# A Mamba, experts and attention block on one core: row loads issued ahead of stores, exponentials ahead of copies, the gate from x

## The chip, the cores and the metric

The kernel runs on one core of one Trainium2 chip. A core has TensorE (PE, with its weight loads as PEld), VectorE (DVE), ScalarE (ACT), GpSimd (POOL) and SyncE (SP); SP and POOL issue nearly all transfers here. The metric is the device time of one execution in microseconds, the median of several runs. Lower is better.

## The reference, cut to what matters

The input x is 4 x 256 x 256, so 1024 tokens of width 256; there is a context of 4 x 256 x 128 beside it. Eight residual blocks follow each other, each as x + tanh(g) * block(layernorm(x)).

```
x += tanh(g) * mamba(context, z=layernorm(x))        # 256 channels x 16 states, y * silu(z)
x += tanh(g) * ternary_swiglu(layernorm(x))          # dense, 704 wide
x += tanh(g) * attention(layernorm(x), context)      # 16 heads of 128
x += tanh(g) * experts(layernorm(x))                 # 16 experts, 4 a token, and a shared one
x += tanh(g) * attention(layernorm(x), context)      # 16 heads of 16, two key sets (240 and 16 keys)
x += tanh(g) * experts(layernorm(x))                 # 8 experts, 2 a token
x += tanh(g) * quantised_swiglu(layernorm(x), ...)   # int8-like linear layers
x  = x + tanh(g) * mixture_of_depths(layernorm(x))   # 64 of 256 tokens each
# in mamba:
dt = softplus(dt_low @ W + b);  dA = exp(dt * -exp(A_log))
state = state * dA + (dt * u) * B;  y = sum(state * C) + D * u;  out = y * silu(z)
```

The softplus is computed as max(v, 0) + log(1 + exp(-|v|)) with the rounding of 1 + e made up for by a remainder. All is in f32, but for the products that spread B and C over the channels, which are in bf16 pieces.

## The kernel before, in words

The program is written per engine by hand: each engine's function issues its instructions in order, and semaphore waits join them. The order of work is set by this and by two helpers. A part of a stage that runs beside another is a generator, and a loop advances it by `step()` once or twice in each of its steps; `later(n, part)` lets n of those steps pass first, `both` advances several parts at once. Constants such as KEYS, QUERIES and OVER say after how many steps a part begins or goes on.

**Mamba** (`mamba_*`, lines 356 to 775). A prelude computes convolution, projection and softplus for the first half of the tokens. Then come 32 units, `for s in range(UNITS)`, 16 states for each of two halves of the tokens. In each unit ACT copies the spread B and C and computes exp(dt A) into PSUM (`dA`, line 610), DVE multiplies dt u by B (`dBu`, line 728) and runs the scan (line 735) for two chunks of channels, POOL multiplies the state by C (`HC`, line 418) and PE adds up over states. In odd units one of the two dBu products is POOL's (line 410). Work for the second half lies beside: convolutions on PE in units 0 to 3, silus and the gate on ACT in unit 4 (lines 556 and 617, with their table loads), softplus in units 8 to 11 (`relu`, `plus_one`, `remainder`, `softplus` on DVE, `magnitude`, `exponential`, `logarithm` on ACT). `norm_dve` (line 246) normalises x on DVE: eight tiles for the gate in units 0 and 1, four for the dense layer in unit 21.

**Sorted experts** (class Sorted, lines 1296 to 1890). Tokens are sorted by expert into 31 tiles of 128 rows for each half, scattered by POOL into the DRAM buffer `tokens`. A tile's rows are loaded in pairs by SP (`sorted_rows_sp`, line 1402) into a ring of six row buffers, three pairs, turned by PE (line 1638), pushed through gate, up and down products (lines 1654 and 1668), copied out by DVE (line 1760) and stored in pairs by SP (`sorted_results_sp`, line 1411) from a ring of four. SP's order:

```
    for i in range(ahead):
        sorted_rows_sp(k, m, 0, i)
    for g in range(2 * pairs):
        sorted_results_sp(k, m, *divmod(g, pairs))
        if g + ahead < 2 * pairs:
            sorted_rows_sp(k, m, *divmod(g + ahead, pairs))
```

with ahead = 4. `steps_of` (line 1611) runs the steps and beside them the shared expert, the head of the second half (scatters by POOL included), and the keys and queries of the second attention (`attention2_keys_*`, `attention2_queries_*`, transposes at line 2374). `combined_*` gathers the four results of a token back (POOL) and adds them (DVE). `last()` starts the second attention.

**Second attention** (lines 2200 to 2870). 32 steps, each two heads of one batch of 256 tokens. A step is: scores on PE (line 2311), maxima and negation on DVE (`a2_maxima_dve`, lines 2344 to 2350), four exponentials and one over the small key set on ACT (`a2_exponentials_act`, lines 2330 and 2332), transposes on PE (line 2669), copies of the transposed halves on ACT (line 2757) and DVE (line 2820), and the product with V on PE (line 2687) one step later. Beside it run the second half of the combining, of keys and of queries, and the head of the next experts.

**After it** the last three blocks run from 917 us on; they are not touched.

Of the kernel before, what the change touches and what calls it, by code (L numbers as in the profile page):

```python
# [46 lines left out]
    "softplus_a": ("U", "low", "gate", "abs", "sp_exp", "ln", "A_exp"), "rounded_a": ("q_xround", "q_wround", "q_xq_a", "q_wq_a"),  # L47
# [3 lines left out]
    "vector_steps": ("a2_newton", "a2_root", "A", "conv_w", "relu", "sp_1", "split", "bc3", "DT", "DU", "a2_KT", "a2_Qb", "a2_xc", "a2_cen",  # L51
# [5 lines left out]
                   "sets", "skip_w", "e_steps", "e_zeros"),  # L57
# [192 lines left out]
def turn_pe(k, tag, h, banks):  # L250
# [3 lines left out]
    for j in range(HT):  # L254
        t = HT * h + j
        k.pe.wait_ge(*k.s.at("xn", tag, t))
# [132 lines left out]
def mamba_pool(k, m):  # L389
# [7 lines left out]
    for c in range(m.NI):  # L397
        nc.gpsimd.tensor_scalar(m.skip[:, c, :], k.ident[:, :], k.col("Dp", c), None,
                                ALU.mult).then_inc(*tick("skip_w", c))
    pool.wait_ge(*at("sel", 1))  # L400
    nc.gpsimd.tensor_copy(m.sel, m.row.unsqueeze(2).broadcast_to([P, n, P])).then_inc(*tick("sel", 2))
    for h in range(2):
        deviation_pool(k, "m", h)
    for s in range(m.UNITS):
        if s + 1 < m.UNITS and shared_out(s + 1):
            pool.wait_ge(*at("Bs", s + 1))
            pool.wait_ge(*at("DU", (s + 1) // m.NSTATE))
# [12 lines left out]
        if s == 20:  # L420
            deviation_pool(k, "d", 0)
    pool.wait_ge(*at("tg"))
# [10 lines left out]
def mamba_pe(k, m):  # L433
# [73 lines left out]
    for s in range(m.UNITS):  # L507
# [8 lines left out]
        if s == 0:  # L516
            pe.wait_ge(*at("cp_in1"))
            pe.wait_ge(*at("relu", 0, 0))
# [3 lines left out]
        elif s == 2:  # L522
            pe.wait_ge(*at("relu", 0, 1))
# [7 lines left out]
        elif s == 12:  # L531
            for c in range(NI):
                pe.wait_ge(*at("relu", 1, c))
# [4 lines left out]
        elif s == 22:  # L538
            k.free[4], k.free[5] = [("x_m", 0)], [("x_m", 1)]
            turn_pe(k, "d", 0, (4, 5))  # L540
# [9 lines left out]
def mamba_act(k, m):  # L550
# [14 lines left out]
    def magnitude(h):  # L565
        for c in range(NI):
            act.wait_ge(*at("dt_ps", h, c))
            if h:
                act.wait_ge(*at("sp_v", 0))
            nc.scalar.activation(m.E[:, c, :], bank[m.bank_dt[h][c]], ACT.Abs,  # L570
                                 bias=k.col("dt_b", c)).then_inc(*tick("abs", h, c))

    def exponential(h):
        act.wait_ge(*at("abs", h, 1))
        nc.scalar.activation(m.E, m.E, ACT.Exp, scale=-1.0).then_inc(*tick("sp_exp", h))

    def logarithm(h):
        act.wait_ge(*at("sp_1", h))
        nc.scalar.activation(m.DU[:, h], m.DT[:, h], ACT.Ln).then_inc(*tick("ln", h))
# [3 lines left out]
    for c in range(NI):  # L583
        silu(0, c)
    low(0)
    magnitude(0)
    exponential(0)
# [3 lines left out]
    logarithm(0)  # L591
# [41 lines left out]
def mamba_dve(k, m):  # L633
# [80 lines left out]
    for c in range(NI):  # L714
        relu(0, c)
# [3105 lines left out]
```

## Time and profile before

| | us |
|---|---|
| median of three runs | 1123.99 |
| lowest and highest run | 1120.36, 1125.01 |
| the profiled execution | 1122.85 |
| its span | 1121.5 |
| PE busy in the span | 940.6 (84%) |
| DVE busy | 732.9 (65%) |
| ACT busy | 519.5 (46%) |
| POOL busy | 302.6 (27%) |

An engine is busy while an instruction runs on it; issuing and waiting are not counted. The span runs from the first to the last instruction of the profile; the execution's own time is 1.35 us longer. By stages the span divides at 31.7 (the prelude ends), 169.5 (Mamba ends), 576 (the sorted experts begin), 735 (the second attention begins) and 917 us (its successor). In a row of the timeline, what stands in brackets is the engine's idle time before the instruction and what ended it.

### The profile page before, as it was taken

The numbers are of one execution on the slowest core, as the hardware profiler recorded it, in microseconds if no ns is written. First come the engines' busy times: TensorE is split into PE (matmuls) and PEld (weight loads), VectorE is DVE, ScalarE is ACT, GpSimd is POOL, SyncE is SP. The second block draws the span as 40 slices with busy tenths as digits, with TensorE's granted clock in tenths as the row PEclk, the third lists the DMA queues.
The fourth block names the chain that finished last, engine by engine and source line by source line (L and its number), as shares of the span: only waits on it lengthen the run. The fifth ranks groups of instructions, "written<-read, shape, count | busy, mean of one in ns | idle before, by whom it ended". The sixth has DMA issues, their size and how long they took to land.

```text
span 1121.5 us, 14900 instructions
## 1 busy us (share of the span) xinstructions
PE 940.6 (84%) x4834; PEld 673.0 (60%) x4834; DVE 732.9 (65%) x1864; ACT 519.5 (46%) x1330; POOL 302.6 (27%) x281
## 2 busy tenths in 40 slices
PE   5666679999999999999998888886678888986646
PEld 2222233578999998888977656753445555543445
DVE  5989994336666667777756425669677755567653
ACT  3575461136666666556643323354356542132331
POOL 3477792121111112154103305144112100011110
PEclk9898899999999999999999999998899899989678
DMA  8500001011101154022004425321000003211100
GB/s 306 214 1 0 0 1 47 1 31 41 43 30 43 43 209 158 30 89 79 22 11 155 128 94 183 119 81 49 28 1 1 2 1 136 85 43 36 62 19 19
DMA packets 28356, 73.96 MB, mean 66 GB/s; under 512 B 4076, under 2 KB 5366, under 8 KB 27640
## 3 DMA queue, kind: packets, MB, share of 16 engines
q1 hardware_dynamic: 24344, 63.28, 16.3%
q0 software_dynamic: 3072, 8.39, 2.3%
q10 hardware_dynamic: 864, 1.34, 0.3%
q8 instruction: 40, 0.66, 0.2%
q14 instruction: 36, 0.29, 0.1%
HBM read 50.98 MB, written 22.02 MB: 65 GB/s over the span
## 4 chain that ended last, share of the span: by engine, by line
PE 60%; DVE 15%; DMA 4%; ACT 3%; issue 3%; POOL 1%; SPq 0%; DVEq 0%; POOLq 0%
PE psum L946 5%; PE psum L2049 5%; PE psum L1138 5%; PE psum L1149 5%; PE psum L1118 4%; DMA arena<-tokens 4%; PE psum L807 4%; PE psum L1654 4%; PE psum L949 3%; PE psum L1129 2%; PE psum L970 2%; PE psum L818 2%; DVE arena L2345 2%; PE psum L2068 2%; ACT arena L2330 1%
## 5 line engine op out<-in xcount | busy, mean ns | idle before, releaser
L1028 POOL TENSOR_TENSOR arena<-arena,mhalf 128x8 f32<-128x8 f32 x32 | 54.0, 1687 | 247.3 <-DVE arena L1013 247.3
L1250 DVE SCALAR_TENSOR_TENSOR X<-psum,arena,X 128x256 f32<-128x256 f32 x128 | 55.9, 478 | 65.8 <-PE psum L1149 65.7
L418 POOL TENSOR_TENSOR arena<-arena 128x512 f32<-128x512 f32 x64 | 83.2, 1326 | 6.7 <-DVE arena L735 4.6
L735 DVE TENSOR_TENSOR_SCAN arena<-psum,arena 128x512 f32<-128x512 f32 x64 | 74.6, 1207 | 3.3 <-ACT psum L610 1.8
L1192 ACT ACTIVATE arena<-psum,arena 128x256 f32<-128x256 f32 x128 | 60.0, 477 | 34.7 <-DVE arena L1229 32.3
L1760 DVE COPY arena<-psum 128x256 f32<-128x256 f32 x62 | 26.2, 423 | 71.3 <-PE psum L1668 71.1
L481 PE MATMUL psum<-arena,ident 128*128 128x512 f32 x128 | 70.5, 674 | 1.1 <-POOL arena L418 0.8
L2330 ACT ACTIVATE arena<-psum,arena 128x240 f32<-128x240 f32 x128 | 57.4, 464 | 24.8 <-DVE arena L2350 20.7
L1654 PE MATMUL psum<-arena 128*128 x248 | 66.3, 391 | 2.6 <-DVE arena L1749 2.2
L1149 PE MATMUL psum<-arena 128*128 128x256 f32 x256 | 65.9, 380 | 1.2 <-DVE X L1250 1.1
L1138 PE MATMUL psum<-arena 128*128 128x256 f32 x256 | 65.8, 380 | 0.0
L1118 PE MATMUL psum<-arena 128*128 128x256 f32 x256 | 65.8, 380 | 0.0
L946 PEld LDWEIGHTS psum<-arena,xT 128*128 128x128 f32 x512 | 61.9, 192 | 1.4
L946 PE MATMUL psum<-arena,xT 128*128 128x128 f32 x512 | 62.3, 275 | 0.0
L239 POOL TENSOR_TENSOR rstd<-rstd,mhalf 128x4 f32<-128x4 f32 x16 | 16.3, 1019 | 169.6 <-DVE rstd L232 169.5
L2049 PE MATMUL psum<-xT,arena 128*128 128x512 f32 x128 | 60.7, 615 | 1.3 <-ACT arena L3102 1.2
L475 PE MATMUL psum<-arena 96*128 96x512 bf16 x64 | 21.2, 416 | 43.3 <-DVE arena L728 43.2
L984 ACT ACTIVATE arena<-psum 128x512 f32<-128x512 f32 x64 | 38.3, 598 | 34.8 <-PE psum L946 17.8
L2669 PE MATMUL psum<-ident,arena 128*128 128x128 f32 x256 | 37.4, 291 | 19.5 <-ACT arena L2332 17.5
L1204 ACT COPY arena<-psum 128x512 f32<-128x512 f32 x64 | 37.6, 588 | 33.6 <-PE psum L1129 33.5
L1118 PEld LDWEIGHTS psum<-arena 128*128 128x128 f32 x256 | 48.2, 190 | 6.6 <-issue 0.3
L1149 PEld LDWEIGHTS psum<-arena 128*128 128x128 f32 x256 | 46.3, 190 | 7.0 <-issue 1.4
(348 smaller groups left out, 2282.2 us busy)
## 6 DMA issues: line engine op xcount, KB each, us to landing
arena<-in_w SPq DMA_DIRECT2D x32, 384.0 KB, 3.0
tokens<-arena SPq DMA_DIRECT2D x2, 4096.0 KB, 22.9
arena<-tokens SPq DMA_DIRECT2D x32, 256.0 KB, 3.1
results<-arena SPq DMA_DIRECT2D x32, 256.0 KB, 2.0
arena<-in_moe SPq DMA_DIRECT2D x17, 384.0 KB, 3.0
arena<-in_moe SPq DMA_DIRECT2D x4, 1536.0 KB, 13.3
arena<-in_w SPq DMA_DIRECT2D x2, 1024.0 KB, 6.0
arena<-in_gu SPq DMA_DIRECT2D x1, 1280.0 KB, 5.9
```

The source lines that it names most:

```text
L418: nc.gpsimd.tensor_tensor(m.HC[:, v, :], m.Hs[:, v, :], m.Cs[:, s % 2, :], ALU.mult).then_inc(*tick("HC", s, c))
L481: nc.tensor.matmul(bank[m.bank_Y[h][c]], k.ident[:, :], m.HC[:, 2 * (s % 2) + c, :], start=False, stop=n == NSTATE - 1).then_inc(*tick("y_ ...
L735: nc.vector.tensor_tensor_scan(m.Hs[:, 2 * (s % 2) + c, :], bank[m.bank_dA[c]], input_of(m, s, c), 0.0, ALU.mult, ALU.add).then_inc(*tick( ...
L946: mm = nc.tensor.matmul(bank[b][:, j * P:(j + 1) * P], k.xT[:, c, t * P:(t + 1) * P], m.W[:, p, c * P:(c + 1) * P], start=c == 0, stop=c = ...
L1118: mm = nc.tensor.matmul(bank[w][:, j * S:(j + 1) * S], m.Q[:, N % 2, i * S + j * P:i * S + (j + 1) * P], m.K[:, N % 2, i * S:(i + 1) * S], ...
L1138: mm = nc.tensor.matmul(bank[4][:, 0:S], m.ctok[:, 2 * m.batch(u) + c, :], m.PT[:, u % 2, c, :], start=c == 0, stop=c == 1)
L1149: mm = nc.tensor.matmul(bank[5][:, j * D:(j + 1) * D], m.Z[:, u % 2, j * P:(j + 1) * P], m.M[:, h, :], start=True, stop=True)
L1192: e = nc.scalar.activation(m.Pr[:, w, j, :], bank[w][:, j * S:(j + 1) * S], ACT.Exp, bias=m.nb[:, w, j:j + 1], scale=m.SCALE, accum_out=m. ...
L1250: a = nc.vector.scalar_tensor_tensor(k.X[:, t, :], bank[5][:, j * D:(j + 1) * D], m.ri[:, u % 4, j:j + 1], k.X[:, t, :], ALU.mult, ALU.add)
L1654: mm = nc.tensor.matmul(bank[b][:, 0:D], m.xgT[:, n % 2, c, :], m.W[:, bass.ds(place + c * D, D)], start=c == 0, stop=c == DC - 1)
L2049: mm = nc.tensor.matmul(bank[b], m.W[:, slot, which, c * P:(c + 1) * P], k.xT[:, c, cols], start=c == 0, stop=c == DC - 1)
L2330: nc.scalar.activation(pr[:, a, 0:KM], v[:, a, 0:KM], ACT.Exp, bias=m.nb[:, u, a:a + 1], scale=m.SCALE, accum_out=m.sums[:, a % 2, places[ ...
```

## The change: what it does

**Mamba.** The normalised x is no longer written for the gate. ACT computes the gate of each tile as Silu(rstd * x + shift), where shift is -mean * rstd, made by POOL: five tiles between the two silus of the prelude, two behind them, the last in unit 5. All eight tiles' statistics are done at once, POOL's power is on 128x8. Relu moves from DVE to ACT (`rectified`), the softplus works by chunk of channels, one table set with both exponential and logarithm is loaded ahead (twice in all), silus, last gate tile and tanh form one block in unit 5 ahead of its exponentials. The softplus of the second half spreads over units 8 to 14. The dense layer's norm moves from DVE (unit 21) to ACT (units 21 and 22) with a shift by POOL, and its transposes from unit 22 to 24.

**Sorted experts.** SP issues the rows of pair g + 4 ahead of the store of pair g. From the 54th step on two steps of the beside work are taken for each tile. `last()` moves behind the work of its step on ACT and DVE, and PE and DVE start two steps of the second attention there. The waits that pace scatters and gathers change, and the constants: keys begin at 17 and not 18 and pass to their transposes after 12 steps and not 9, queries begin at 22 and not 19 and pass after 12 and not 9.

**Second attention.** ACT issues the exponentials of step s + 1 ahead of its copy of step s. PE computes the scores of step s + 2 behind the transposes of step s (before: of s + 1 ahead of them), DVE the maxima of step s + 2 behind its copy of step s (before: of s + 1 at the start). Two beside steps are taken for the first 12 steps and not 11; the combining of the second half begins after 7 and not 5, keys after 2 and not 1 (POOL's part 11 and not 9), queries after 14 and not 12.

```diff
+    pool.wait_ge(*at("var", "m"))
+    nc.gpsimd.tensor_tensor(k.rstd[:, :], k.rstd[:, :], k.mhalf[:, 0:NT], ALU.pow).then_inc(*tick("rstd", "m"))
+    pool.wait_ge(*at("rstd", "m"))
+    nc.gpsimd.tensor_tensor(k.shift[:, :], k.shift[:, :], k.rstd[:, :], ALU.mult).then_inc(*tick("shift_p", "m"))
     pool.wait_ge(*at("sel", 1))
     nc.gpsimd.tensor_copy(m.sel, m.row.unsqueeze(2).broadcast_to([P, n, P])).then_inc(*tick("sel", 2))
-    for h in range(2):
-        deviation_pool(k, "m", h)
...
             deviation_pool(k, "d", 0)
+            pool.wait_ge(*at("rstd", "d", 0))
+            nc.gpsimd.tensor_tensor(k.shift[:, 0:HT], k.shift[:, 0:HT], k.rstd[:, 0:HT], ALU.mult).then_inc(
+                *tick("shift_p", "d", 0))
...
             k.free[4], k.free[5] = [("x_m", 0)], [("x_m", 1)]
-            turn_pe(k, "d", 0, (4, 5))
+            turn_pe(k, "d", 0, (4, 5), "xn_a")
...
+    def gate(tiles):
+        act.wait_ge(*at("shift_p", "m"))
+        for t in tiles:
+            a = nc.scalar.activation(m.gate[:, t, :], k.X[:, t, :], ACT.Silu, scale=k.rstd[:, t:t + 1],
+                                     bias=k.shift[:, t:t + 1])
+        if t == NT - 1:
+            a.then_inc(*tick("gate"))
...
+    def rectified(h, c):
+        nc.scalar.activation(m.V[:, c, :], bank[m.bank_dt[h][c]], ACT.Relu,
+                             bias=k.col("dt_b", c)).then_inc(*tick("rectified", h, c))
...
+    def norm(t):
+        act.wait_ge(*at("shift_p", "d", t // HT))
+        nc.scalar.activation(k.xn[:, t, :], k.X[:, t, :], ACT.Identity, scale=k.rstd[:, t:t + 1],
+                             bias=k.shift[:, t:t + 1]).then_inc(*tick("xn_a", "d", t))
 
     table_act(k, ACT.Silu, "m_silu")
     act.wait_ge(*at("cols_in"))
-    for c in range(NI):
-        silu(0, c)
+    silu(0, 0)
+    gate(range(0, 5))
+    silu(0, 1)
+    gate(range(5, 7))
     low(0)
-    magnitude(0)
-    exponential(0)
+    nc.scalar.preload_act_table_set("natural_log_exp_and_others")
     al = COLS["A_log"][0]
     nc.scalar.activation(m.A, k.cols[:, al:al + 32].rearrange("p (c n) -> p c n", c=2),
                          ACT.Exp).then_inc(*tick("A_exp"))
-    logarithm(0)
-    table_act(k, ACT.Exp, "m_exp")
+    magnitude(0, 0)
+    exponential(0, 0)
+    rectified(0, 0)
+    magnitude(0, 1)
+    exponential(0, 1)
+    logarithm(0, 0)
+    rectified(0, 1)
+    logarithm(0, 1)
...
+        if s == 5:
+            for c in range(NI):
+                silu(1, c)
+            gate(range(7, NT))
+            act.wait_ge(*at("rows_in"))
+            nc.scalar.activation(k.tg[:, :], k.row("g"), ACT.Tanh).then_inc(*tick("tg"))
+            nc.scalar.preload_act_table_set("natural_log_exp_and_others")
         for c in range(NI):
+            act.wait_ge(*at("DT", h, c))
             if s:
                 act.wait_ge(*at("scan", s - 1, c))
             nc.scalar.activation(bank[m.bank_dA[c]].rearrange("p (b t) -> p b t", b=2)[:, :, 1:S],
                                  m.DT[:, h, c, :].rearrange("p (b t) -> p b t", b=2)[:, :, 1:S], ACT.Exp,
...
-            act.wait_ge(*at("xn", "m", NT - 1))
-            nc.scalar.activation(m.gate, k.xn[:, :, :], ACT.Silu).then_inc(*tick("gate"))
-        elif s == 6:
+        if s == 6:
             low(1)
         elif s == 8:
-            magnitude(1)
+            for c in range(NI):
+                magnitude(1, c)
         elif s == 9:
-            exponential(1)
+            for c in range(NI):
+                rectified(1, c)
         elif s == 10:
-            logarithm(1)
+            for c in range(NI):
+                exponential(1, c)
         elif s == 11:
-            act.wait_ge(*at("rows_in"))
-            nc.scalar.activation(k.tg[:, :], k.row("g"), ACT.Tanh).then_inc(*tick("tg"))
-        elif s == 23:
+            for c in range(NI):
+                logarithm(1, c)
+        elif s in (21, 22):
+            for t in range(2 * (s - 21), 2 * (s - 20)):
+                norm(t)
+        elif s == 25:
             turned_act(k, "d", 0, (4, 5))
...
-    def relu(h, c):
-        dve.wait_ge(*at("abs", h, c))
-        nc.vector.tensor_scalar(m.V[:, c, :], bank[m.bank_dt[h][c]], k.col("dt_b", c), 0.0, ALU.add,
-                                ALU.max).then_inc(*tick("relu", h, c))
...
+    for t in range(NT):
+        dve.wait_ge(*at("bn_stats", "m", t))
+        a = nc.vector.bn_aggr(k.mv[:, t, :], k.stats[:, t, :])
+    a.then_inc(*tick("bn_aggr", "m"))
+    dve.wait_ge(*at("bn_aggr", "m"))
+    nc.vector.tensor_scalar(k.shift[:, :], k.mv[:, :, 0], -1.0, None, ALU.mult)
+    nc.vector.tensor_scalar(k.rstd[:, :], k.mv[:, :, 1], 1e-5, None, ALU.add).then_inc(*tick("var", "m"))
...
+    remainder(0, 0)
+    plus_one(0, 1)
+    softplus(0, 0)
+    remainder(0, 1)
+    softplus(0, 1)
     for s in range(m.UNITS):
         h = s // NSTATE
-        dve.wait_ge(*at("DU", h))
...
-        if s < 2:
-            norm_dve(k, "m", s)
...
+            remainder(1, s - 11)
+        elif s in (13, 14):
+            softplus(1, s - 13)
         elif s == 17:
             for c in range(NI):
                 gated(0, c)
...
         if g + ahead < 2 * pairs:
             sorted_rows_sp(k, m, *divmod(g + ahead, pairs))
+        sorted_results_sp(k, m, *divmod(g, pairs))
...
         if h and q and q % 4 == 0:
-            pool.wait_ge(*at("e_up", tag, 7 + q))
...
         step_of(n)
-        step(beside[h])
+        for _ in range(2 if n >= m.NS + m.CLOSE else 1):
+            step(beside[h])
...
     def step_of(n):
-        if n == total:
-            last()
         if n + 2 < total:
             turned(n + 2)
         if n + 1 < total:
             silu(n + 1)
         if 1 <= n <= total:
             hidden_turned(n - 1)
+        if n == total:
+            last()
...
-        if n == total:
-            last()
         if n < total:
             mul(n)
         if n >= 2:
             result(n - 2)
+        if n == total:
+            last()
...
-            pool.wait_ge(*at("a2_T", q // 3 - 1, 1))
-        elif not h and q and q % 4 == 0:
-            pool.wait_ge(*at("e_up", tag, m.NS + 5 + 3 * q // 4))
+        if h and q % 5 in (0, 3):
+            pool.wait_ge(*at("a2_T", q // 5 * 2 + q % 5 // 3, 1))
+        elif not h and q and q % 2 == 0:
+            pool.wait_ge(*at("e_up", tag, m.NS + 5 + q))
         if not h and q >= m.RING:
...
             bass.IndirectOffsetOnAxis(ap=m.rowk[h][:, q:q + 1], axis=0)).then_inc(*k.s.landed(name, tag, h, q))
-        if q % 3 if h else q % 2:
+        if q % 5 in (1, 2, 4) if h else q % 2:
+            yield
+        if h and q % 5 == 4:
...
+        if q % 2:
+            yield
+        if h == 0 and q % 2:
             yield
...
-        if s + 1 < B * STEPS:
-            a2_scores_pe(k, m, s + 1)
         transposed(s)
+        if s + 2 < B * STEPS:
...
-        for _ in range(2 if s < 11 else 1):
+        for _ in range(2 if s < 12 else 1):
...
+        if s + 1 < B * STEPS:
+            a2_exponentials_act(k, m, s + 1)
         act.wait_ge(*at("a2_T", s, 0))
         if s >= 2:
             act.wait_ge(*at("a2_AV", s - 2))
         nc.scalar.copy(m.PT[:, 2 * u, :, :], bank[4].rearrange("p (t d) -> p t d", t=2)).then_inc(*tick("a2_PTa", s))
-        if s + 1 < B * STEPS:
-            a2_exponentials_act(k, m, s + 1)
...
-        if s + 1 < B * STEPS:
-            a2_maxima_dve(k, m, s + 1)
...
+        if s + 2 < B * STEPS:
+            a2_maxima_dve(k, m, s + 2)
...
-KEYS, COMBINED, QUERIES, OVER, KEYS_OVER = 18, 7, 19, 9, 11
+KEYS, COMBINED, QUERIES, OVER, KEYS_OVER, SECOND_OVER = 17, 7, 22, 12, 12, 9
...
-                           later(KEYS, attention2_keys_pe(k, a2, 0, ex, OVER))),
+                           later(KEYS, attention2_keys_pe(k, a2, 0, ex, KEYS_OVER))),
                       both(shared_pe(k, m1, 1, ex), later(QUERIES, attention2_queries_pe(k, a2, 0, ex, OVER)))),
-              lambda: a2_scores_pe(k, a2, 0))
-    attention2_pe(k, a2, (both(later(1, attention2_keys_pe(k, a2, 1, at2, KEYS_OVER)),
-                               later(12, attention2_queries_pe(k, a2, 1, at2, OVER))),
+              lambda: (a2_scores_pe(k, a2, 0), a2_scores_pe(k, a2, 1)))
+    attention2_pe(k, a2, (both(later(2, attention2_keys_pe(k, a2, 1, at2, KEYS_OVER)),
+                               later(14, attention2_queries_pe(k, a2, 1, at2, SECOND_OVER))),
...
     attention2_dve(k, a2, (
-        both(later(5, combined_dve(k, m1, 1, "a2")), later(1, attention2_keys_dve(k, a2, 1, at2, KEYS_OVER)),
-             later(12, attention2_queries_dve(k, a2, 1, at2, OVER))),
+        both(later(7, combined_dve(k, m1, 1, "a2")), later(2, attention2_keys_dve(k, a2, 1, at2, KEYS_OVER)),
+             later(14, attention2_queries_dve(k, a2, 1, at2, SECOND_OVER))),
...
-        both(combined_pool(k, m1, 1), later(9, attention2_keys_pool(k, a2, 1, 0)), later(12, attention2_queries_pool(k, a2, 1))),
+        both(combined_pool(k, m1, 1), later(11, attention2_keys_pool(k, a2, 1, 0)), later(14, attention2_queries_pool(k, a2, 1))),
```

## Rows read from the trace of the kernel before

**Rows 1.** The page's part 4: chain that ended last, shares of the span by engine

```profile
PE 60%; DVE 15%; DMA 4%; ACT 3%; issue 3%; POOL 1%; SPq 0%; DVEq 0%; POOLq 0%
```

**Rows 2.** Busy time by stage: stretch, length, PE, PEld, DVE, ACT, POOL (instructions), PEclk, DMA share, GB/s

```profile
31.70:169.50 137.80, 98.64 (x229) 38.97 (x230) 129.74 (x151) 78.99 (x126) 101.75 (x80) 0.88 0.08 33
169.50:576.00 406.50, 398.66 (x2339) 331.05 (x2338) 252.06 (x606) 225.04 (x550) 86.19 (x68) 1.00 0.18 60
576.00:735.00 159.00, 135.86 (x689) 105.99 (x688) 78.44 (x257) 57.83 (x201) 44.91 (x50) 0.98 0.38 124
735.00:917.00 182.00, 139.90 (x922) 90.58 (x923) 136.40 (x495) 92.59 (x342) 44.11 (x50) 0.92 0.07 23
```

**Rows 3.** Timeline of a steady pair of Mamba's units: start, us, engine, line, operation

```profile
150.09 1.26 DVE L728 TENSOR_TENSOR arena<-arena,psum 128x512 f32<-128x512 f32 x2
...
153.73 4.96 POOL L418 TENSOR_TENSOR arena<-arena 128x512 f32<-128x512 f32 x4
...
156.52 1.26 DVE L728 TENSOR_TENSOR arena<-arena,psum 128x512 f32<-128x512 f32 x2
```

**Rows 4.** Timeline of Mamba's units 0 to 6

```profile
31.71 1.29 DVE L728 TENSOR_TENSOR arena<-arena,psum 128x512 f32<-128x512 f32 x2
...
35.16 3.48 DVE L246 TENSOR_SCALAR xn<-X,mv,rstd 128x256 f32<-128x256 f32 x4
...
41.60 2.39 DVE L246 TENSOR_SCALAR xn<-X,mv,rstd 128x256 f32<-128x256 f32 x4
...
51.94 1.28 ACT L556 ACT_TABLE_LOAD   x1
53.23 1.27 ACT L556 ACTIVATE arena<-psum,cols 128x512 f32<-128x512 f32 x2
54.39 1.91 ACT L617 ACTIVATE arena<-xn 128x2048 f32<-128x2048 f32 x1
...
61.55 1.26 DVE L728 TENSOR_TENSOR arena<-arena,psum 128x512 f32<-128x512 f32 x2
```

**Rows 5.** Timeline of Mamba's units 8 to 10

```profile
75.83 1.38 DVE L661 TENSOR_SCALAR arena<-psum,cols 128x512 f32<-128x512 f32 x2
...
80.97 1.28 ACT L579 ACT_TABLE_LOAD   x1
```

**Rows 6.** Timeline of Mamba's unit 21

```profile
133.44 3.26 DVE L246 TENSOR_SCALAR xn<-X,mv,rstd 128x256 f32<-128x256 f32 x4 [0.61 <-POOL rstd L239]
```

**Rows 7.** The page's part 5: a group, busy, mean ns of one, idle before

```profile
L1028 POOL TENSOR_TENSOR arena<-arena,mhalf 128x8 f32<-128x8 f32 x32 | 54.0, 1687 | 247.3 <-DVE arena L1013 247.3
```

**Rows 8.** PE's waits, 576 to 740 us: us in total, times, longest

```profile
PE psum L1638 <- DMA arena<-tokens: 16.0, 13, 2.5
PE psum L2374 <- POOL arena L2437: 3.8, 1, 3.8
```

**Rows 9.** Timeline of SP's queue in the sorted experts

```profile
595.35 0.32 SPq L1411 DMA_DIRECT2D results<-arena  x1
595.71 0.43 SPq L1402 DMA_DIRECT2D arena<-tokens  x1
```

**Rows 10.** Chain of waits, 590 to 665 us: start, us, what

```profile
617.06 5.31 DMA arena<-tokens
```

**Rows 11.** Timeline of PE at the end of the sorted experts

```profile
740.20 0.69 PE L1668 MATMUL psum<-arena 128*128 x2 [2.65 <-ACT arena L1716]
```

**Rows 12.** PE's waits, 741 to 914 us

```profile
PE psum L2669 <- ACT arena L2332: 17.5, 11, 5.9
PE psum L2687 <- DVE arena L2820: 7.5, 3, 4.8
```

**Rows 13.** Timeline of PE in the second attention, the transposes of two steps

```profile
862.20 1.09 PE L2669 MATMUL psum<-ident,arena 128*128 128x128 f32 x8
...
865.46 1.17 PE L2669 MATMUL psum<-ident,arena 128*128 128x128 f32 x8
```

**Rows 14.** Busy time in a stretch of the second attention

```profile
765.00:790.00 25.00, 13.05 (x72) 7.45 (x72) 24.34 (x78) 8.17 (x32) 8.23 (x8) 0.80 0.19 59
```

More of the change, by code:

```diff
@@ L577, in logarithm, with magnitude @@
[L577 to L579 removed]
+    def gate(tiles):
[5 more added lines that the diff above has]
+            a.then_inc(*tick("gate"))
+    def magnitude(h, c):
+        act.wait_ge(*at("dt_ps", h, c))
+        if h:
+            act.wait_ge(*at("sp_v", 0, c))
+        nc.scalar.activation(m.E[:, c, :], bank[m.bank_dt[h][c]], ACT.Abs,
+                             bias=k.col("dt_b", c)).then_inc(*tick("abs", h, c))
@@ new lines, in rectified, with exponential, logarithm @@
+    def rectified(h, c):
+        nc.scalar.activation(m.V[:, c, :], bank[m.bank_dt[h][c]], ACT.Relu,
+                             bias=k.col("dt_b", c)).then_inc(*tick("rectified", h, c))
+    def exponential(h, c):
+        act.wait_ge(*at("abs", h, c))
+        nc.scalar.activation(m.E[:, c, :], m.E[:, c, :], ACT.Exp, scale=-1.0).then_inc(*tick("sp_exp", h, c))
+    def logarithm(h, c):
+        act.wait_ge(*at("sp_1", h, c))
+        nc.scalar.activation(m.DU[:, h, c, :], m.DT[:, h, c, :], ACT.Ln).then_inc(*tick("ln", h, c))
@@ L757, in mamba_dve @@
                 added(b)
-            deviation_dve(k, "d", 0)
-        elif s == 21:
-            norm_dve(k, "d", 0)
-        elif s == 23:
+            for t in range(HT):
+                dve.wait_ge(*at("bn_stats", "d", t))
+                a = nc.vector.bn_aggr(k.mv[:, t, :], k.stats[:, t, :])
+            a.then_inc(*tick("bn_aggr", "d", 0))
+            dve.wait_ge(*at("bn_aggr", "d", 0))
+            nc.vector.tensor_scalar(k.shift[:, 0:HT], k.mv[:, 0:HT, 0], -1.0, None, ALU.mult)
+            nc.vector.tensor_scalar(k.rstd[:, 0:HT], k.mv[:, 0:HT, 1], 1e-5, None, ALU.add).then_inc(*tick("var", "d", 0))
+        elif s == 25:
             turned_dve(k, "d", 0, (4, 5))
@@ L1301 @@
     DOWN = 12
+    CLOSE = 22
     def __init__(self, k, tag, experts, keep, gate):
@@ L2766, in attention2_act @@
             nc.scalar.copy(m.OS[:, 0:2, :], bank[6].rearrange("p (q t) -> p q t", q=2)).then_inc(*tick("a2_OSa", b))
-        for _ in range(2 if s < 11 else 1):
+        for _ in range(2 if s < 12 else 1):
             step(beside[s // 16])
@@ L2835, in attention2_dve @@
             nc.vector.tensor_copy(m.OS[:, 2:4, :], bank[7].rearrange("p (q t) -> p q t", q=2)).then_inc(*tick("a2_OSv", b))
-        for _ in range(2 if s < 11 else 1):
+        for _ in range(2 if s < 12 else 1):
             step(beside[s // 16])
@@ L2866, in attention2_pool @@
             a2_fetch_values_pool(k, m, b + 1, 0)
-        for _ in range(2 if s < 11 else 1):
+        for _ in range(2 if s < 12 else 1):
             step(beside[s // 16])
```

105 lines of the change are left out of this document (40 added, 65 removed).

## The prediction

> **What bounds the kernel now.** First the chain that ended last: 60% of the span lies on PE, 15% on DVE, 4% on DMA [rows 1], so PE bounds most stages and something else bounds a few. Then the engines' busy time by stage, to find those few [rows 2]. The reader is to see four cases. Mamba's loop (31.7 to 169.5) has DVE busy 129.74 of 137.80 us: DVE bounds it. The dense layer with the first attention has PE busy 398.66 of 406.50: no part of the change acts there, so what Mamba gains comes out at the end whole. The sorted experts have PE busy 135.86 of 159.00 and the second attention 139.90 of 182.00, with no other engine full: there PE waits, 23 and 42 us, and the list of PE's waits says for whom. Last the timelines around those waits.
>
> **Mamba.** A steady pair of units lasts from 150.09 to 156.52, 6.43 us, with DVE filled by three dBu products and four scans, and POOL close behind: four HC products take 4.96 us, and its one dBu product in a pair a quarter of that, 1.24, together 6.2 of 6.43 [rows 3].
>
> Units 0 to 5 run from 31.71 to 61.55, 29.84 us where three steady pairs are 19.29: 10.55 too many [rows 4]. Of these 3.48 + 2.39 = 5.87 are the norms of the tiles on DVE, which the change drops, since the gate now reads x on ACT. The other 4.68 come from ACT's block at unit 4: a table load 1.28, two silus 1.27, the 2048-wide gate 1.91, and a second load I put at the same 1.28, 5.74 together, so the loop paid 0.82 of it. After the change the block at unit 5 has two loads (2.56), the silus (1.27), one gate tile and a tanh (0.6, an estimate: a tile is an eighth of the 1.91 with some overhead), 4.4 in all; by the same share 3.6. With the norms gone, PE's convolutions for the second half, beside units 0 to 3, come into view; no row shows their cost uncovered, bounds 0 and the 5.87 that covered them; I take 2.4, nearer the lower half because in units 2 and 3, where the norms are already past, the pair shows no excess. So 10.55 - 6.0 = 4.5 gained, bounds 2 and 7.
>
> In units 8 to 14 relu (1.38 on DVE) leaves for ACT, and ACT's two table loads (one shown, 1.28) go [rows 5]. The other softplus steps stay on DVE in halves of the same total. At least part of the relu is gained, at most 1.38 + 2.56 = 3.9; I take 1.9, bounds 0.5 and 3.9.
>
> At unit 21 DVE waits 0.61 for POOL and then spends 3.26 on the dense norm [rows 6]. ACT takes it over in four tiles of two units, with room; but POOL multiplies a shift more, behind its HC products, on an engine with 0.2 free per pair. I take 1.7 of the 3.87, bounds 0 and 3.9.
>
> The prelude loses two table loads (2.56) and takes in seven gate tiles (about 0.4 each) ahead of the first exponential, and its softplus now waits for POOL's chain of shift_p: one pow on 128x8, which POOL does in 1.69 elsewhere [rows 7]. I charge 0.8, bounds -1 and 1.5. Mamba: -4.5 - 1.9 - 1.7 + 0.8 = **-7.3**.
>
> A rule of the Trainium skill speaks against one of these edits. The row: relu from PSUM is 1.38 for two 128x512 on DVE [rows 5], an activation of that shape from PSUM 1.27 for two on ACT [rows 4]. "ScalarE: Activation LUTs", Rules for kernel authors, wants relu and multiplications on VectorE, not ScalarE, with up to three times the speed there in bf16. By that relu would become 3 x 1.38 = 4.1 us of ACT, 2.8 more than by the row, and Mamba would gain 4.5 and not 7.3; here the operands are f32 and the rows are level, so I go by them.
>
> **Sorted experts.** PE waits for row loads 13 times, 16.0 us in all, the longest 2.5; and once 3.8 for POOL's product under the keys' transposes [rows 8]. SP issues the store of a result pair first, at 595.35, and the load four pairs on behind it at 595.71 [rows 9]; so the load waits for DVE's result although its buffer was free earlier. In code the load's buffer is free when the pair g+1 is transposed, two tiles before the result of pair g. 62 tiles in 159.00 us are 2.56 each, less the 23/62 = 0.37 of waits 2.2, with the work beside them; two tiles are some 4 us, more than the longest wait. A load took 5.31 once [rows 10], so I leave one wait of 2.5. The store stands behind the load now; the load's wait ends first, so the store loses only the 0.43 of an issue, and the four result buffers cover it; were they not to, DVE's result waits and each store costs up to that 2.5 again. SP has nothing else queued here.
>
> The first keys' transposes come 12 steps after the step that starts their norm instead of 9, on a start one step earlier, so POOL's product has two tiles (some 4 us) more, which covers the 3.8. Against it, two steps of beside work per tile from tile 53 on press the second attention's queries together; no row shows it, bounds 0 and the 3.8 of the keys' wait come back; I take the middle, 1.9. So -16.0 + 2.5 - 3.8 + 1.9 = **-15.4**, bounds -20 and -2.
>
> **From the experts into the second attention.** At 740.20 PE waited 2.65 for ACT's copy, which is queued behind the first exponentials [rows 11]. The change puts these last on ACT and DVE: **-2.5**, bounds 0 and -4 (the wait may only move to the next copy, or the first two steps come sooner with it).
>
> **Second attention.** PE waits for the exponentials (L2332) 11 times, 17.5 us, and for DVE's half of the copies (L2820) 7.5 [rows 12]. Undisturbed steps come at 862.20 and 865.46, 3.26 apart [rows 13], and there PE is nearly full; so the loss lies in the steps with work beside them. Now ACT does the exponentials of step s+1 before the copy of step s, and PE and DVE make scores and maxima two steps ahead. The exponentials no longer wait for the copy, and DVE no longer does maxima just before they are needed. This can win all waits only where DVE has room, and between 765 and 790 it is busy 24.34 of 25.00 [rows 14]; the combining of experts that fills it starts two steps later now, the queries likewise, but the work stays. I take 0.8 of the 17.5, 14.0, and 3 of the 7.5: **-17**, bounds -8 (half of the 17.5, DVE full) and -25 (all of both). The changed copy on ACT comes up to one exponential block later; PE's product with V for that step is behind the transposes of the next, which hide it; without that cover it is rival D.
>
> **Sum.** -7.3 - 15.4 - 2.5 - 17 = -42.2. The profiled execution took 1122.85 (span 1121.5 and 1.35 around it), so 1080.7, say **1081**. The median of the three runs, 1123.99, is 1.14 above that execution and inside 1120.36 to 1125.01; I leave it.
>
> **Rivals.** *A: DVE's sum binds the second attention.* For it: the full stretch [rows 14]. Against: before and after that stretch the waits go on. Attention then gives 8, the transition nothing: 1122.85 - 7.3 - 15.4 - 8 = 1092.
>
> *B: loads come no sooner.* If loads issued earlier only share their DMA engines with the stores and POOL's gathers, each takes longer and the 16.0 stay; sorted then gives 3.8 - 1.9 less 0.6 of crowding, 1.3: 1122.85 - 7.3 - 1.3 - 2.5 - 17 = 1095. For it: the 5.31 of one load [rows 10]. Against: the waits are short beside the lead won. "DMA: Bandwidth & Descriptors", Issuing engines are not separate DMA queues, says that transfers from SP and GpSimd run on the same 16 engines and interleave, which is this mechanism; no row here tells how much of the 5.31 was that.
>
> *C: everything flows.* Sorted gives all 19.8, the transition 2.5, attention the 25 and 5 of the 42 - 25 = 17 us that PE is idle there besides: 1122.85 - 7.3 - 19.8 - 2.5 - 30 = 1063.
>
> *D, slower: ACT falls into lockstep.* Place: the copy of step s queued behind exponentials s+1, which wait for maxima that DVE, full of beside work, makes late; then PE's next product waits and look-ahead is gone. Price: the mean wait of today, 17.5/11 = 1.6, in each of 31 steps, 49.3 instead of 17.5, +31.8 and with PTv's about +33: 1122.85 - 7.3 - 15.4 - 2.5 + 33 = 1131. It decides from about 27 of the 31 steps, where the loss passes the other parts' 25. Against: steps of 3.26 [rows 13], where ACT and DVE still keep up.
>
> **How the numbers follow.** Forecast 0.45, A 0.22, B 0.13, C 0.14, D 0.06. The likeliest own range is 1072 to 1090. A and B together end at 1122.85 - 7.3 - 1.3 - 8 = 1106, and C just above 1060: 1060 to 1106 leaves out D, the tail of C and a little of each, under 2 in 10. A measurement of this kernel can't tell under 0.5%, 5.6 us, from no change. Slower by more than that: D, 0.06. Within: a mild D, or B with a Mamba that loses, 0.04 (taken from A and B). Faster: 0.90.
>
> **What would show it.** Mamba's loop shorter by about 8 and no tensor_scalar on xn in it, with PE's and ACT's rows of unit 5 as the largest gap. PE's wait for rows under 4 us, with loads ahead of stores on SP by two tiles. PE's wait for exponentials under 5 us and steps of 3.3 to 4.5 us beside the work; DVE still above 0.9 in the first 50 us would speak for A. Wrong would be: a later stage giving the time back (the stages behind 917 longer), rows waits as before (B), or step distances above 6 (D).

## The result, and the profile after

The changed kernel takes 1090.37 us (median of 8 runs, 1088.17 to 1092.36), the kernel before in the same series 1120.91 (8 runs, 1119.04 to 1125.01). The ratio is 0.9721, 95% interval 0.9704 to 0.9738: 30.5 us less. The forecast was 1081 and 42.2 less; the time lies in its range of 1060 to 1106. Of its four terms two came out near their size and two did not, so the stages have to be read one by one. Markers for this are the first product of the dense layer, the first scores of the second attention, and its first and last transposes. First the timeline of PE before (start, us, engine, line, operation):

```profile
174.48 10.46 PE L807 MATMUL psum<-xT,arena 128*128 128x512 f32 x24
...
735.72 1.14 PE L2311 MATMUL psum<-arena 64*128 64x256 f32 x8 [1.07 <-DVE arena L2273]
...
741.88 1.09 PE L2669 MATMUL psum<-ident,arena 128*128 128x128 f32 x8
...
913.91 1.09 PE L2669 MATMUL psum<-ident,arena 128*128 128x128 f32 x8 [1.18 <-ACT arena L2332]
```

The same timeline of the changed kernel:

```profile
171.98 10.47 PE L844 MATMUL psum<-xT,arena 128*128 128x512 f32 x24
...
717.97 1.14 PE L2355 MATMUL psum<-arena 64*128 64x256 f32 x8
...
724.62 1.97 PE L2713 MATMUL psum<-ident,arena 128*128 128x128 f32 x8 [2.00 <-ACT arena L2376]
...
881.18 1.06 PE L2713 MATMUL psum<-ident,arena 128*128 128x128 f32 x8 [0.75 <-ACT arena L2803]
```

How much earlier a marker comes than before, less what the marker ahead of it had already gained, is what the stage between them gave. The last stage ends with the span, 1121.5 and 1090.1, so the traces differ by 31.4 where the medians differ by 30.5.

| stage | forecast | measured |
|---|---|---|
| Mamba | -7.3 | 171.98 - 174.48 = -2.5 |
| sorted experts | -15.4 | -17.75 + 2.50 = -15.2 |
| start of the second attention | -2.5 | -17.26 + 17.75 = +0.5 |
| second attention | -17 | -32.73 + 17.26 = -15.5 |
| what follows | 0 | -31.4 + 32.73 = +1.3 |

Busy time by stage after (stretch, length, PE, PEld, DVE, ACT, POOL, granted clock, DMA share, GB/s; the bounds follow the stages):

```profile
32.20:167.00 134.80, 100.38 (x229) 39.85 (x230) 124.03 (x144) 78.36 (x132) 101.45 (x81) 0.87 0.07 30
167.00:573.50 406.50, 398.69 (x2339) 331.09 (x2338) 251.97 (x606) 224.83 (x550) 86.09 (x68) 1.00 0.18 60
573.50:718.00 144.50, 131.87 (x691) 105.01 (x690) 80.01 (x259) 56.94 (x200) 44.38 (x49) 1.00 0.41 135
718.00:884.00 166.00, 137.96 (x922) 89.75 (x921) 135.24 (x491) 91.34 (x341) 44.34 (x51) 0.92 0.08 26
```

Against [rows 2], DVE in Mamba's loop has 5.7 us less to do, but the loop got only 2 to 3 us shorter: DVE is idle for 10.8 us of it where it was for 8.1. The dense layer and the first attention take the same time to a tenth, so Mamba's gain passes through them, as forecast. PE has nearly the same work in the sorted experts and waits 12.6 instead of 23 us; 4 us of busy time went as well, with two instructions more, and TensorE's mean granted clock in that stage is 1.00 where it was 0.98.

PE's waits after, in the sorted experts (us in total, times, longest):

```profile
PE psum L1694 <- DVE arena L1789: 9.0, 9, 2.6
PE psum L1694 <- ACT arena L1743: 1.4, 3, 0.5
```

No wait for rows is left of 16.0, and none for POOL of 3.8 [rows 8]. In their place DVE's product of gate and up is late, 9.0 where the same line of the kernel before had 2.2:

```profile
PE psum L1654 <- DVE arena L1749: 2.2, 4, 0.9
```

SP's queue after shows how the loads became early:

```profile
596.47 0.32 SPq L1450 DMA_DIRECT2D results<-arena  x1
596.83 0.43 SPq L1441 DMA_DIRECT2D arena<-tokens  x1
```

A load still follows a store by 0.36 us, as in [rows 9]. But by the new order of the program it is the load of one pair farther on. Since it still comes right behind a store, it waited for its turn and not for its buffer, and its lead is the two tiles of the forecast.

In the second attention after, PE waits for:

```profile
PE psum L2713 <- DVE arena L2862: 6.1, 3, 4.1
PE psum L2751 <- ACT arena L2803: 5.2, 3, 2.4
PE psum L2731 <- DVE arena L2862: 2.8, 1, 2.8
PE psum L2713 <- ACT arena L2803: 2.6, 4, 0.8
...
PE psum L2713 <- ACT arena L2376: 2.0, 1, 2.0
```

The exponentials (L2332 before, L2376 now) held PE for 17.5 us in 11 waits [rows 12], now for 2.0 in one, that of the first step. DVE's and ACT's copies hold it instead, for 16.7 us in these lines.

### The profile page after: what moved, and what is told of

The parts are those of the page before. It is cut to its first block, busy times and chain, and to the rows that moved or that the text cites. A ratio compares the mean times of both kernels' runs of the same rounds, so it can differ in the third digit from the quotient of the medians.

```text
span 1090.1 us, 14926 instructions
## 1 busy us (share of the span) xinstructions
PE 939.4 (86%) x4834; PEld 673.0 (62%) x4834; DVE 724.0 (66%) x1859; ACT 518.6 (48%) x1344; POOL 301.7 (28%) x282
## 4 chain that ended last, share of the span: by engine, by line
PE 65%; DVE 15%; issue 3%; ACT 3%; POOL 3%; POOLq 0%; DVEq 0%; ACTq 0%
PE psum L983 5%; PE psum L2093 5%; PE psum L1175 5%; PE psum L1186 5%; PE psum L1694 4%; PE psum L1155 4%; PE psum L844 4%; PE psum L986 3%; PE psum L1166 3%; PE psum L1007 2%; PE psum L855 2%; POOL arena L420 2%; PE psum L2355 2%; PE psum L2713 2%; PE psum L2112 2%
## 5 line engine op out<-in xcount | busy, mean ns | idle before, releaser
L2713 PE MATMUL psum<-ident,arena 128*128 128x128 f32 x256 | 40.0, 300 | 15.7 <-DVE arena L2862 6.1
L1694 PEld LDWEIGHTS psum<-arena 128*128 128x128 f32 x248 | 42.2, 190 | 17.9 <-issue 14.6
L1155 PEld LDWEIGHTS psum<-arena 128*128 128x128 f32 x256 | 48.2, 190 | 6.6 <-issue 0.3
```

The source lines that it names most:

```text
L1155: mm = nc.tensor.matmul(bank[w][:, j * S:(j + 1) * S], m.Q[:, N % 2, i * S + j * P:i * S + (j + 1) * P], m.K[:, N % 2, i * S:(i + 1) * S], ...
L1694: mm = nc.tensor.matmul(bank[b][:, 0:D], m.xgT[:, n % 2, c, :], m.W[:, bass.ds(place + c * D, D)], start=c == 0, stop=c == DC - 1)
L2713: mm = nc.tensor.transpose(bank[4 + w][:, c * S + j * P:c * S + (j + 1) * P], m.Pr[:, u, 2 * w + j, c * P:(c + 1) * P], k.ident[:, :])
```

## The experiments

Each is told with its edit (cut to what matters), what was expected, what came and what follows. A time is the median of four runs where no other number is given; a ratio is to the kernel before in the same series, with its 95% interval. The kernel before took 1121.3 us in the series down to relu's edit (two series, 13 and 11 runs) and 1122.0 in that of the last four kernels (7 runs). The series differ by 1.1 us at most, so changed kernels are also compared with each other.

**The three parts, one at a time.** All of Mamba's functions changed, the rest as before:

> Only Mamba's part of the change, the rest as before. The theory from the trace of the changed kernel: Mamba's end comes 2.5 us earlier (171.98 instead of 174.48 for the first product of the dense layer) and nothing later gives it back, so 1120.9 - 2.5 = 1118.4, with units 8 to 15 some 2 us longer than before. Rival, the prediction's -7.3: 1113.6, the rest having been lost only because the other parts moved with it.

1117.09 (10 runs, 1113.38 to 1120.6), ratio 0.9956, interval 0.9931 to 0.9982. That is 4.2 us less, 2.0 to 7.7 by the interval. The dense layer's first product comes at 172.74 in its trace, 1.7 earlier than before, near the 2.5 of the theory. The 7.3 of the forecast is near the end of the interval; the other parts did not take it away.

SP's order alone:

```diff
 for g in range(2 * pairs):
-    sorted_results_sp(k, m, *divmod(g, pairs))
     if g + ahead < 2 * pairs:
         sorted_rows_sp(k, m, *divmod(g + ahead, pairs))
+    sorted_results_sp(k, m, *divmod(g, pairs))
```

> Only SP's order in the sorted experts changed, rows ahead of stores. The theory: all 16.0 us of waits for rows go, DVE's products become late in their place for some 5 of them, so 9 to 12 us are gained: about 1110. Rival B of the prediction: loads only queue with stores and gathers, waits for rows stay near 16 and the time within 2 us of 1120.9.

1108.87, ratio 0.9896 (0.9856 to 0.9936): 12 us. PE's waits in its trace:

```profile
PE psum L1654 <- DVE arena L1749: 4.1, 6, 1.4
PE psum L2374 <- POOL arena L2437: 3.8, 1, 3.8
```

The 16.0 for rows are gone at one stroke, a load lands 3.0 us after its issue by the median where it was 2.9 before, and rival B falls. The keys' wait stays, as it must.

The order in the second attention alone, with the edit in shortened form:

```diff
 # PE
-    scores(s + 1); transposed(s)
+    transposed(s); scores(s + 2)
 # ACT
-    copy(s); exponentials(s + 1)
+    exponentials(s + 1); copy(s)
 # DVE
-    maxima(s + 1); ...; copy(s)
+    ...; copy(s); maxima(s + 2)
 # the start: last() behind the step's work, scores and maxima of steps 0 and 1
```

> Only the order in the second attention: exponentials ahead of the copy, scores and maxima two steps ahead, and the start moved behind the step's work; all constants and the work beside as before. The theory: two thirds of the 15.5 us that the stage gained come from the order, 9 to 12 us, the rest from the later start of the work beside: about 1110. Rival A: DVE is full in the first half, only the undisturbed steps gain, under 6 us: 1115 or more. Rival D: lockstep, slower than 1120.9.

1108.18, ratio 0.9873 (0.9832 to 0.9914): 13 us. First and last transposes lie at 741.72 and 898.65, 156.93 apart; in the changed kernel 724.62 and 881.18, 156.56 apart. So the gain of the stage is in the order and none that can be told in the constants. Traces of the same attention code differ by 3 us here, though: the changed kernel's 156.6 are 153.5 to 155.5 in the four variants below that edit Mamba alone.

**All three, without the constants.** The three edits together, on the starts, paces and beside steps of before:

> Mamba's part, SP's order and the second attention's order together, on the constants, paces and number of beside steps of the kernel before. The theory: the three add up, 1121.3 - 4.2 - 12.4 - 13.1 = 1091.6, and the constants are worth about a microsecond, so the time is that of the changed kernel within 3 us. Rival: the later starts and the two beside steps per tile carry part of the gain, 1096 or more without them.

1089.79, ratio 0.9718 (0.9683 to 0.9752): the changed kernel's time. The parts add up: 4.2 + 12.4 + 13.1 = 29.7, and 31.5 were measured. The moved constants are worth nothing that this can tell. Its waits in the sorted experts show why:

```profile
PE psum L1691 <- DVE arena L1786: 4.9, 7, 1.4
PE psum L2411 <- POOL arena L2474: 3.8, 1, 3.8
```

With the old constants PE waits 4.9 for DVE and 3.8 for the keys, 8.7; with the new ones 9.0 for DVE and none for the keys. The 3.8 was moved and not gained.

**Why Mamba gave so little.** Units 8 to 15 took 72.38 to 108.89, 36.5 us, before and 68.92 to 107.52, 38.6, after (starts of their dBu products), where the forecast has 1.9 less. The changed kernel's timeline of unit 11:

```profile
79.06 2.89 DVE L697 TENSOR_SCALAR arena<-arena 128x512 f32<-128x512 f32 x2
...
83.94 2.94 POOL L420 TENSOR_TENSOR arena<-arena 128x512 f32<-128x512 f32 x2 [0.86 <-DVE arena L772]
84.89 0.86 DVE L702 SCALAR_TENSOR_TENSOR arena<-arena 128x512 f32<-128x512 f32 x1
...
85.79 1.64 DVE L706 TENSOR_TENSOR arena<-arena 128x512 f32<-128x512 f32 x1
```

The subtraction L706 takes 1.64 here; the same line took 0.69 in the prelude, where POOL is idle from 20.8 to 34.8:

```profile
30.07 0.69 DVE L706 TENSOR_TENSOR arena<-arena 128x512 f32<-128x512 f32 x1
```

The old whole-width form took 1.23 in the prelude of the kernel before and 2.17 in its loop, 0.94 more too:

```profile
27.87 1.23 DVE L674 TENSOR_TENSOR arena<-arena 128x1024 f32<-128x1024 f32 x1
...
86.25 2.17 DVE L674 TENSOR_TENSOR arena<-arena 128x1024 f32<-128x1024 f32 x1
```

So in this line the loss goes by the operation, not by its width, and the change cuts each operation in two. Not every operation loses as much: L702 just ahead loses 0.17, and plus_one (L697), with one operand, takes 2.89 for two where one took 0.42 in the prelude. All halves of the five operations add up to 12.77 us of DVE in the loop, the whole ones before to 8.44. Two kernels test this. First, the five operations once over both chunks, on the changed kernel:

```diff
-            for c in range(NI):
-                plus_one(1, c)
-        elif s in (11, 12):
-            remainder(1, s - 11)
-        elif s in (13, 14):
-            softplus(1, s - 13)
+            plus_one_whole()
+        elif s == 11:
+            remainder_whole()
+        elif s == 13:
+            softplus_whole()
```

> The changed kernel, but DVE's five softplus operations for the second half of the tokens run once over both chunks (128x1024) instead of twice over 128x512. The theory: beside POOL's products such an operation loses a fixed 0.9 to 1.0 us whatever its width (128x512 0.69 alone, 1.64 beside; 128x1024 1.23 alone, 2.17 beside), so half as many save some 4 us: 1086 instead of 1090.4, units 8 to 15 back to some 35 us. Rival: the loss lies in spreading over units 10 to 14 and not in the count, 1090 as the changed kernel.

1085.61 (1084.07 to 1087.06, no run as long as the shortest of the changed kernel), ratio to before 0.9686 (0.9646 to 0.9725). Units 8 to 15 last 68.60 to 103.57, 35.0, and the five operations take 9.09. By the traces the operations are worth some 3.7 of the 4.8: units 8 to 15 are 3.6 shorter and the dense layer begins 3.8 earlier, while the second attention, which this kernel leaves as it was, happens to be 2.9 shorter. Its timeline:

```profile
78.75 1.75 DVE L719 TENSOR_SCALAR arena<-arena 128x1024 f32<-128x1024 f32 x1
...
83.44 1.73 DVE L723 SCALAR_TENSOR_TENSOR arena<-arena 128x1024 f32<-128x1024 f32 x1
85.20 2.17 DVE L727 TENSOR_TENSOR arena<-arena 128x1024 f32<-128x1024 f32 x1
```

Second, most of POOL's work taken away; the kernel leaves out most of the state's product with C in five units:

```diff
+            w = 32 if 10 <= s <= 14 else 512
-            nc.gpsimd.tensor_tensor(m.HC[:, v, :], m.Hs[:, v, :], ...)
+            nc.gpsimd.tensor_tensor(m.HC[:, v, 0:w], m.Hs[:, v, 0:w], ...)
```

> The changed kernel with POOL's product of state and C in units 10 to 14 cut to 32 of 512 columns, so y lacks part of these states. The theory that DVE's softplus operations are slowed by POOL's products at the same time: DVE's plus_one falls from 2.89 for two to 0.9, its second tensor operation from 1.64 to 0.7, and the kernel gains 5 to 6 us, 1085. Rival: their length has another cause (waits inside, the operand's place), they stay and the kernel gains under 1 us.

1085.82, ratio 0.9684 (0.9651 to 0.9717): 4.6 less than the changed kernel. Units 8 to 15 last 70.03 to 103.21, 33.2, 5.4 less. Its timeline at the same place:

```profile
79.96 1.87 DVE L698 TENSOR_SCALAR arena<-arena 128x512 f32<-128x512 f32 x2
...
84.77 0.67 DVE L703 SCALAR_TENSOR_TENSOR arena<-arena 128x512 f32<-128x512 f32 x1
...
85.47 0.69 DVE L707 TENSOR_TENSOR arena<-arena 128x512 f32<-128x512 f32 x1
```

The split form at its solo time: the cause is POOL at the same time. (Its product of B stays whole, and plus_one at 1.87 still meets one.) "SBUF — State Buffer" of the Trainium skill, Who interferes with whom, has this as a lock: a DVE instruction with two SBUF inputs and a GpSimd instruction that reads SBUF share a port, and the later one blocks until the first is done. The 0.94 and 0.95 lost at either width, less than the 1.27 of one of POOL's products, agree with that.

**Moving more off DVE.** On the kernel with whole operations, 1 + e on ACT:

```diff
+                nc.scalar.activation(m.DT[:, 1, c, :], m.E[:, c, :], ACT.Identity, bias=1.0)
-        elif s == 10:
-            plus_one_whole()
```

> The kernel with the whole softplus operations (1085.6), and 1 + e of the second half made on ACT instead of DVE. The theory: DVE bounds these units, so its 1.75 go: 1084. Rival: ACT's two more operations of 0.6 stand ahead of the exponentials of the next unit and take as much again: 1085.6 or more.

1086.59 (1082.11 to 1088.26, 6 runs), beside 1085.61: no difference can be told. Units 8 to 15 shrink by 0.6 in the trace (68.60 to 102.95); DVE then waits 0.84, until 79.68, for ACT's copy of B, which stands behind the added operations. The rival was nearer.

Relu of the second half back on DVE:

```diff
-                rectified(1, c)
+                nc.vector.tensor_scalar(m.V[:, c, :], bank[...], dt_b, 0.0, ALU.add, ALU.max)
```

> The kernel with the whole softplus operations (1085.6), with relu of the second half back on DVE, as before the change. By the rows (DVE 1.38 for two, ACT 1.27, DVE the bound) the kernel gets 1.4 us slower: 1087. By the Trainium skill's rule that relu belongs on VectorE it would be no slower: 1085.6 or less.

1087.85 (1084.24 to 1089.73, 6 runs), 2.2 above the kernel it is made from, with runs that overlap; in the traces units 8 to 15 last 36.0 and not 35.0. The rows' side is borne out in sign, by about a microsecond; on ACT the two relus of the changed kernel take 1.2 us. The rule of the Trainium skill that wants relu on VectorE ("ScalarE: Activation LUTs", Rules for kernel authors) brings no gain here, in f32 and with DVE the fuller engine.

**Which edit of the second attention gives the gain.** ACT's order alone, on the kernel before:

> The kernel before with one edit, ACT's exponentials of step s+1 ahead of its copy of step s; scores and maxima stay one step ahead. The theory: the two edits of the second attention need each other, since exponentials ahead of the copy only wait there for maxima of the same step; so at most half of the 13.1 us of the full order, 1115 or more. Rival D of the prediction: ACT in lockstep, slower than 1121 by up to 33 us. Rival: this edit alone carries the gain, 1108.

1135.0 (1131.53 to 1141.09), ratio 1.0129 (1.0077 to 1.018): slower. Rival D's mechanism is real for this edit alone. Its lists of waits, first PE, then ACT:

```profile
PE psum L2669 <- ACT arena L2759: 24.0, 16, 7.4
PE psum L2707 <- ACT arena L2759: 8.7, 3, 4.6
PE psum L2687 <- ACT arena L2759: 5.2, 3, 3.4
```

```profile
ACT arena L2330 <- DVE arena L2344: 32.5, 15, 4.3
ACT arena L2330 <- DVE arena L2350: 29.5, 12, 7.0
```

In the kernel before ACT's waits for maxima were:

```profile
ACT arena L2330 <- DVE arena L2350: 18.4, 8, 5.9
...
ACT arena L2330 <- DVE arena L2344: 3.9, 5, 1.7
```

ACT now stands before the exponentials for 62 us waiting for maxima, 22.3 before, with the copy (L2759) queued behind them, and PE waits for that copy, 37.9 us in the lines shown. The waiting for maxima is not the loss by itself: it is 40.9 in the full order, where PE waits 8.8 for the copy. The stage lasts 739.36 to 922.95, 183.6 instead of 172.0: 11.6 more, a third of the 33 that the prediction put on it.

The look-ahead alone, ACT as before:

> The kernel before with the other half alone: scores and maxima two steps ahead (and the start behind the step's work), ACT's copy of step s still ahead of the exponentials of step s+1. The theory: maxima come earlier, but the exponentials still queue behind a copy that waits for PE's transposes, so at most half of the 13.1 us: 1115 or more. Rival: the look-ahead alone carries the gain, 1108.

1103.49 (1101.01, 1102.44, 1104.55 and, in the execution traced, 1109.31), ratio 0.9826 (0.979 to 0.9863). Its trace and that of the full order have the same span (1108.0 and 1107.9), its median is 4.7 lower. In the traces its second attention takes 153.8 from first to last transposes, 172.0 before and 156.9 in the full order; that the spans agree all the same is due to its sorted experts, whose code is that of before in both, and which end 4.3 later than in the other trace. Both my theory and the reason given in the prediction fall: the look-ahead carries the gain by itself, and the exponentials ahead of the copy add nothing to it that can be told. That they cost the 3 us between 153.8 and 156.9 is not shown: four kernels with the full order have the stage in 153.5 to 154.0. Two undisturbed steps in each trace even differ the other way. With the look-ahead alone:

```profile
832.25 1.09 PE L2669 MATMUL psum<-ident,arena 128*128 128x128 f32 x8
835.51 1.09 PE L2669 MATMUL psum<-ident,arena 128*128 128x128 f32 x8
```

With the full order:

```profile
821.32 1.09 PE L2669 MATMUL psum<-ident,arena 128*128 128x128 f32 x8
824.40 1.09 PE L2669 MATMUL psum<-ident,arena 128*128 128x128 f32 x8
```

3.26 a step, as in [rows 13], against 3.08.

**The start, and the least edits.** The changed kernel with the start of the second attention at its old place:

> The changed kernel with the start of the second attention back at its old place, ahead of the step's last copies on ACT and ahead of DVE's. The theory: from the first scores to the first transposes it took 6.2 us before and 6.7 after, so the place is worth nothing within 1 us: 1090. Rival, the prediction's term of 2.5: 1093.

1088.41 (1085.98 to 1090.4), ratio 0.9705 (0.967 to 0.974): no worse than the changed kernel, and the 2 us between them lie within the ranges of their runs. The forecast's 2.5 is not there. In its trace PE waits 2.5 in one piece for DVE's copy in place of ACT's.

The three orders with whole softplus operations, without the moved constants:

> Mamba's part with whole softplus operations, SP's order and the second attention's order, all on the constants, paces and beside steps of the kernel before: the least edits that should carry the whole gain. The theory: 1089.8 less the 4.8 that whole operations gave, 1085. Rival: the constants matter once Mamba ends earlier, 1088 or more.

1088.13 (1082.48 to 1089.67, 6 runs), ratio 0.9701 (0.9667 to 0.9736). It lies between theory and rival, and is not told from the 1085.61 of the kernel with the constants. The lowest median of a kernel that computes everything is 1085.61, the changed one with whole operations.

## Why the prediction held, and where its steps missed

The range held, the likeliest one of 1072 to 1090 did not quite, and 1090.4 lies nearer to rival A's 1092 than to the forecast. That is chance: A has the second attention give 8, and it gave 15.5. Two steps of the forecast failed, in Mamba and at the start of the second attention, and two sizes, of units 0 to 5 and of the sorted experts, were met by errors that offset each other.

- **Mamba, 4.8 of the 10.8 that the traces lack (31.4 for 42.2).** The step that failed is the second one: "The other softplus steps stay on DVE in halves of the same total." They do not: the total went from 8.44 to 12.77, more than relu's 1.38 saved, and units 8 to 15 got 2.1 longer and not 1.9 shorter, 4.0 of the 4.8. Relu and two table loads went, but the halved operations wait for POOL's products twice as often. The row for it was in the trace of before, the same line in the prelude and in the loop, and I read only one of the two.
- **Units 0 to 5** gave 4.1 (29.84 to 25.76) for the 4.5 forecast, from two sizes that offset each other. PE's convolutions cost 0.6 and not 2.4: units 0 to 3 last 32.20 to 45.65, 13.45 for two pairs of 6.43. The ACT block cost 5.9 and not 3.6: its 4.46 (50.53 to 54.99) is as forecast, but now stands ahead of its own unit's exponentials, and the loop pays all of it and more (DVE waits 4.96 in one piece). The dense norm gave 1.1 for 1.7: DVE waits 1.89 in unit 22 for exponentials that now stand behind the norm on ACT, which itself waited for POOL's shift. The prelude cost 0.5 for 0.8, and 0.0 to 1.7 in other traces with the same prelude.
- **Sorted experts.** The cause is shown: the loads were late by their place in SP's queue. That 15.4 came out as 15.2 is in part luck, for the composition is another: all 16.0 of row waits (13.5 forecast), the keys' 3.8 replaced by waits for DVE, and 4 us less busy time of PE, which no term had. PE's busy time in this stage is 135 to 138 us in the five traces with stores first and 131 to 133 in the nine with loads first, for the same work; the last section says what goes with it.
- **Start of the second attention.** From first scores to first transposes it is 6.2 before and 6.7 after. The wait of [rows 11] went, but the exponentials that stood in its way now begin later themselves; the chain is scores, maxima, table load, exponentials, and the move shortens none of them. So the step that failed here takes a wait away that stood beside the path and not on it.
- **Second attention.** 15.5 for 17, and waits for exponentials 2.0 for the 3.5 left over. The first nine steps gave only 3.2 of it (64.37 to 61.13). DVE is busy 42.05 of the first 50 us, 0.84 and not the 0.9 that was to speak for rival A, but 24.03 of 25.00 from 751 to 776; in that stretch A is right, and one step there takes 17.6 us (757.14 to 774.74) and not 3.3 to 4.5. Of the two causes named, the look-ahead carries the gain and the exponentials' place does not, as the two half edits show.
- **The stages behind** took 1.3 more, 208.9 for 207.6. All fourteen traces, with the same code there, have them in 207.2 to 209.3, so this is no sign that time was given back.

## What to carry to other kernels

Where each engine works through its own queue in order, look-ahead has to be given to the producer first: putting the consumer's work ahead in its queue while the producer is still late (ACT alone) cost 13 us, making the producer two steps early gained 18. When a wait is taken away, list what the waiting engine waits for next, and take that as the size; constants that only shift work between two waits give nothing. Before cutting an operation in two for finer steps, compare its time beside its neighbours with its time alone, on every line that is cut: a loss that does not shrink with the width is paid twice.

## What the runs showed of the hardware

A DVE operation on two SBUF operands that meets POOL's products loses up to about 1 us, whether it has 512 columns (0.69 to 1.64) or 1024 (1.23 to 2.17), and two of POOL's products beside such operations of 512 columns take 2.94 to 3.39 where they take 2.5 otherwise. With POOL's products cut to 32 columns the two-operand operations are back at 0.67 and 0.69.

PE's waits come with a lower clock. In the kernel before PE is busy for 6.2 and 5.6 of the 10 us from 640 and from 650 on, and in the next three stretches of 10 us its mean granted clock is 0.83, 0.89 and 0.93, partly at the lower of its two levels (1.2 and 2.4 GHz). In the changed kernel it is 1.00 in every such stretch from 580 to 720. This goes with the 4 us of busy time above; that the waits cause it was not tested by itself.
